# Second layer: causal product by running sums of K-V outer products per token instead of masked scores, normalisations on ACT

### Which function is being tuned?

```python
def _feature(x):
    return jnp.where(x > 0, x + 1.0, jnp.exp(x))
...
        Q = _feature(proj(Wq))
        K = _feature(proj(Wk))
        V = proj(Wv)
        Z = 1.0 / (jnp.einsum('bhtd,bhtd->bht', Q, jnp.cumsum(K, axis=1)) + EPS)
        unnorm = _causal_dot_product(Q, K, V)   # out[t] = Q[t] @ sum_{s<=t} K[s]^T V[s]
        out = unnorm * Z[..., None]
        out = out.transpose(0, 2, 1, 3).reshape(b, t, H * DH)
        return out @ Wo + bo
...
        P = jnp.einsum('bsd,dr->bsr', x, U1)
        H = jax.nn.gelu(jnp.einsum('bsr,rf->bsf', P, V1) + b1)
        Q = jnp.einsum('bsf,fr->bsr', H, U2)
        return jnp.einsum('bsr,rd->bsd', Q, V2) + b2
...
    x = x + L0_attn(xn) + L0_ffn(xn)
    xn = _layernorm(x, axis=-1)
    x = x + L1_attn(xn) + L1_ffn(xn)
```

### Which lines change?

Instead of scores, each token's outer product of K and V is written out (16 heads x 8 x 8 = 1,024 elements) by GpSimd, summed over the earlier tokens by a matmul with the causal mask (and with ones over the sequence's first tile), multiplied by Q on VectorE straight from PSUM, and folded over the eight rows of a head in three additions. The denominator is a scan, a product and a sum. ACT does the normalisations (scale and bias) that VectorE did, and the loops are unrolled with VectorE's root calculation spread between the other work. The last eight tiles' gathers are moved between the outer products. Core of the diff (added lines; the old functions taken out are those shown above):

```diff
+        KV = xg_flat.rearrange("p (q c) -> p q c", q=GT)
...
+        EX, RE, *FE = [xn_flat[:, 1024 * i:1024 * i + 1024].rearrange("p (f c) -> p f c", f=2) for i in range(4)]
...
+        prod = toep2[:, :].rearrange("p (q c) -> p q c", q=GT)
+        by4 = big[:, 0:2048].rearrange("p (q c) -> p q c", q=GT)
+        by2 = big[:, 2048:3072].rearrange("p (q c) -> p q c", q=GT)
+        by1 = big[:, 3072:3584].rearrange("p (q c) -> p q c", q=GT)
+        attn = big[:, 3584:4096]
...
+        pair = [psum[:, 1024 * i:1024 * i + 1024] for i in (1, 2)]
...
+            def outer(n, q):
+                pool.wait_ge(s_f_ready, 2 * n + q // 2 + 1)
+                if n:
+                    pool.wait_ge(s_cum_done, GT * (n - 1) + (q | 1) + 1)
+                else:
+                    pool.wait_ge(s_xc_ready, GROUPS)
+                cols = slice(P * q, P * q + P)
+                shape = [P, DH, H, DH]
+                pool.tensor_tensor(KV[:, q, :].rearrange("p (d h e) -> p d h e", d=DH, h=H),
+                                   FE[n % 2][:, 1, cols].rearrange("p (d h a) -> p d h a", d=DH, a=1).broadcast_to(shape),
+                                   V[n % 2][:, cols].rearrange("p (a h e) -> p a h e", a=1, h=H).broadcast_to(shape), ALU.mult).then_inc(s_kv_ready, 1)
+            for t in range(TILES - 2 * GT):
+                gather(t)
+            outer(0, 0)
+            outer(0, 1)
+            base(2)
+            outer(0, 2)
+            outer(0, 3)
+            for n in range(1, GROUPS):
+                if n <= 4:
+                    for t in range(2):
+                        gather(TILES - 2 * GT + 2 * (n - 1) + t)
+                outer(n, 0)
+                outer(n, 1)
+                biases(n - 1)
+                if n + 2 < GROUPS:
+                    base(n + 2)
+                outer(n, 2)
+                outer(n, 3)
+            biases(GROUPS - 1)
...
+            def running(g, q):
+                pe.wait_ge(s_kv_ready, GT * g + q + 1)
+                if GT * g + q > 1:
+                    pe.wait_ge(s_prod_ready, GT * g + q - 1)
+                for w in range(2):
+                    cols = slice(512 * w, 512 * w + 512)
+                    last = mm(pair[q % 2][:, cols], causal[:, :], KV[:, q, cols], start=True, stop=q % 2 == 0)
                 if q % 2:
+                    for w in range(2):
+                        cols = slice(512 * w, 512 * w + 512)
+                        last = mm(pair[1][:, cols], ones_sq[:, :], KV[:, q - 1, cols], start=False, stop=True)
+                last.then_inc(s_cum_done, 1)
...
+            for n in range(GROUPS + 1):
+                g = n - 1
+                if n < GROUPS:
+                    turned_rows(n)
+                    pe.wait_ge(s_n_T, n + 1)
+                    projected(n, 0)
+                    projected(n, 1)
+                if g > 0:
+                    attended(g - 1)
+                if g >= 0:
+                    running(g, 2)
+                if g > 0:
+                    combined(g - 1)
+                if n < GROUPS:
+                    low_rank(n)
+                    projected(n, 2)
+                    projected(n, 3)
+                if g >= 0:
+                    running(g, 3)
+                if n < GROUPS:
+                    pe.wait_ge(s_pt_ready, n + 1)
                     for c in range(FC):
+                        hidden_rows(n, c)
+                    running(n, 0)
+                    back_rank(n)
+                    running(n, 1)
+            attended(GROUPS - 1)
+            combined(GROUPS - 1)
...
+            def evicted(n, q):
+                act.wait_ge(s_a_done, 2 * GT * n + q + 1)
+                if n:
+                    act.wait_ge(s_f_ready, 2 * (n - 1) + q // 2 + 1)
+                cols = slice(P * q, P * q + P)
+                qk = bank[q % 2][:, 0:2 * P].rearrange("p (f c) -> p f c", f=2)
+                nc.scalar.activation(EX[:, :, cols], qk, ACT.Exp)
+                nc.scalar.activation(RE[:, :, cols], qk, ACT.Relu)
+                copy(V[n % 2][:, cols], bank[q % 2][:, 2 * P:3 * P]).then_inc(s_a_free, 1)
+            def scaled(m, ahead):
+                act.wait_ge(s_norm_ready, m)
+                for q in range(GT):
+                    nc.scalar.activation(xn[:, m % 2, q, :], x_all[:, GT * m + q, :], ACT.Identity, scale=rstd12[:, q:q + 1],
+                                         bias=nmr[:, q:q + 1]).then_inc(s_n_ready, 1)
+                for g in ahead:
+                    at = GT * (1 + g - ahead[0])
+                    for q in range(GT):
+                        t = GT * g + q
+                        last = nc.scalar.activation(y_all[:, t, :], y_all[:, t, :], ACT.Identity, scale=rstd12[:, at + q:at + q + 1],
+                                                    bias=nmr[:, at + q:at + q + 1])
+                    last.then_inc(s_yn_ready, 1)
...
+            def feature(n, i):
+                dve.wait_ge(s_a_free, 2 * GT * n + 2 * i + 2)
+                cols = slice(2 * P * i, 2 * P * i + 2 * P)
+                v.scalar_tensor_tensor(out=FE[n % 2][:, :, cols], in0=EX[:, :, cols], scalar=1.0, in1=RE[:, :, cols],
+                                       op0=ALU.min, op1=ALU.add).then_inc(s_f_ready, 1)
+            def read_out(g, q):
+                dve.wait_ge(s_cum_done, GT * g + q + 1)
+                dve.wait_ge(s_f_ready, 2 * g + 2)
+                v.tensor_tensor(prod[:, q, :].rearrange("p (c e) -> p c e", e=DH), pair[q % 2].rearrange("p (c e) -> p c e", e=DH),
+                                FE[g % 2][:, 0, P * q:P * q + P].rearrange("p (c a) -> p c a", a=1).broadcast_to([P, P, DH]),
+                                ALU.mult).then_inc(s_prod_ready, 1)
+            def fold4(g, i):
+                dve.wait_ge(s_prod_ready, GT * g + 2 * i + 2)
+                at = slice(2 * i, 2 * i + 2)
+                v.tensor_tensor(by4[:, at, :], prod[:, at, 0:512], prod[:, at, 512:1024], ALU.add).then_inc(s_by4_ready, 1)
+            def fold2(g):
+                dve.wait_ge(s_by4_ready, 2 * g + 2)
+                v.tensor_tensor(by2, by4[:, :, 0:256], by4[:, :, 256:512], ALU.add).then_inc(s_by2_ready, 1)
+            def fold1(g):
+                dve.wait_ge(s_by2_ready, g + 1)
+                v.tensor_tensor(by1, by2[:, :, 0:128], by2[:, :, 128:256], ALU.add).then_inc(s_by1_ready, 1)
+            def key_sums(g):
+                dve.wait_ge(s_f_ready, 2 * g + 2)
+                v.tensor_tensor_scan(cumK, scan_mask[:, :], FE[g % 2][:, 1, :], 0.0, ALU.mult, ALU.add).then_inc(s_cumk_ready, 1)
+            def weigh(g):
+                dve.wait_ge(s_cumk_ready, g + 1)
+                v.tensor_tensor(denprod, FE[g % 2][:, 0, :], cumK, ALU.mult).then_inc(s_denprod_ready, 1)
+            def denominator(g):
+                dve.wait_ge(s_denprod_ready, g + 1)
+                v.tensor_reduce(z[:, :, :], denprod.rearrange("p (q d h) -> p q h d", q=GT, d=DH), AXX, ALU.add).then_inc(s_den_ready, 1)
+            def guard(g):
                 dve.wait_ge(s_den_ready, g + 1)
+                v.tensor_scalar(z[:, :, :], z[:, :, :], 1e-6, None, ALU.add).then_inc(s_eps_added, 1)
+            def invert(g):
+                dve.wait_ge(s_eps_added, g + 1)
+                v.reciprocal(z[:, :, :], z[:, :, :]).then_inc(s_z_ready, 1)
+            def attention(g):
+                dve.wait_ge(s_z_ready, g + 1)
+                dve.wait_ge(s_by1_ready, g + 1)
+                shape = [P, GT * H, DH]
+                v.tensor_tensor(attn.rearrange("p (c e) -> p c e", e=DH), big[:, 3072:3584].rearrange("p (c e) -> p c e", e=DH),
+                                z[:, :, :].rearrange("p q (h a) -> p (q h) a", a=1).broadcast_to(shape), ALU.mult).then_inc(s_attn_ready, 1)
+            def delivered(g):
                 dve.wait_ge(s_y_done, g + 1)
                 dve.wait_ge(s_bias_ready, g + 2)
+                if g > 1:
+                    dve.wait_ge(s_out_stored[g % 2], 16 * (g // 2))
+                v.tensor_tensor(yo[g % 2].rearrange("p (q d) -> p q d", q=GT), bank[6][:, :].rearrange("p (q d) -> p q d", q=GT),
+                                x_all[:, GT * g:GT * g + GT, :], ALU.add).then_inc(s_out_ready, 1)
...
+            for g in range(GROUPS):
+                n, m = g + 1, g + 2
+                front, norm = n < GROUPS, m < GROUPS
+                ahead = (m + 2,) if m + 2 < GROUPS else ()
+                w = GT + GT * len(ahead)
+                read_out(g, 0)
+                if norm:
+                    dve.wait_ge(s_base_ready, m - 1)
+                    outputs(m, 0)
+                read_out(g, 1)
+                if norm:
+                    dve.wait_ge(s_x_added, 2 * m + 1)
+                    outputs(m, 1)
+                if front:
+                    feature(n, 0)
+                if norm:
+                    collected(m, ahead)
+                fold4(g, 0)
+                if norm:
+                    spread_of(m, w)
+                read_out(g, 2)
```

(216 more changed lines are left out.)

307 lines of the change are left out of this document (67 added, 240 removed).

### Where does the old version spend its time?

One profiled execution on the slowest core, in us unless ns is written; L12 is line 12 of the kernel. 1 busy time (PEld: TensorE's weight loads), 2 busy tenths in 40 slices (PEclk: granted clock), 3 DMA queues, 4 the chain that ended last, 5 costly groups with the idle time before them and its releaser, 6 DMA issues.

```text
span 597.9 us, 13562 instructions
## 1 busy us (share of the span) xinstructions
PE 508.7 (85%) x3828; PEld 391.8 (66%) x3829; DVE 413.1 (69%) x1350; ACT 271.8 (45%) x601; POOL 263.9 (44%) x313
## 2 busy tenths in 40 slices
PE   2899986523999999999956459899999999999996
PEld 2899982322899999999934324466666656566655
DVE  5988104200368888888853685989899999997673
ACT  0326763312666666666512145154443535354520
POOL 6110777775055555555545778652523030400000
PEclk9999987975999999999978768699999999999999
DMA  7998116915611222222269111110100000000000
GB/s 178 254 300 242 54 49 200 335 54 166 208 55 57 68 69 74 70 66 75 65 197 295 44 53 46 36 37 19 37 18 18 0 18 0 18 0 19 1 18 19
DMA packets 75279, 52.74 MB, mean 88 GB/s; under 512 B 10480, under 2 KB 71792, under 8 KB 75248
## 3 DMA queue, kind: packets, MB, share of 16 engines
q1 hardware_dynamic: 64960, 37.67, 22.0%
q0 software_dynamic: 4096, 8.40, 4.7%
q10 hardware_dynamic: 6192, 6.29, 3.2%
HBM read 35.37 MB, written 16.97 MB: 88 GB/s over the span
## 4 chain that ended last, share of the span: by engine, by line
PE 49%; POOL 17%; DVE 16%; issue 9%; DMA 6%; DVEq 1%; SPq 1%; POOLq 0%; ACT 0%; ACTq 0%
PE bank L696 11%; PE bank L685 10%; POOL slots_in L462 10%; PE bank L756 8%; POOL w_sb L511 6%; PE bank L743 5%; DMA xt<-slots_in 2%; DVE toep L1290 2%; DVE big L1325 2%; DVE mid L1290 2%; DVE x_all L1262 2%; PE bank L678 1%; PE bank L591 1%; DVE stats L1012 1%; DMA x_all<-in_x 1%
## 5 line engine op out<-in xcount | busy, mean ns | idle before, releaser
L462 POOL DMA_INDIRECT slots_in<-xn_all,pos x64 | 62.8, 981 | 38.6 <-DVE pos L1154 19.4
L685 PE MATMUL bank<-xT,mid 128*128 128x256 f32 x320 | 78.0, 388 | 1.2 <-ACT mid L911 1.2
L696 PEld LDWEIGHTS bank<-w_sb,mid 128*128 128x128 f32 x640 | 77.6, 192 | 2.0
L696 PE MATMUL bank<-w_sb,mid 128*128 x640 | 77.7, 275 | 0.0
L511 POOL DMA_INDIRECT w_sb<-slots_out,pos x64 | 61.8, 966 | 27.1 <-issue 17.8
L920 ACT ACTIVATE mid<-bank,b_sb 128x256 f32<-128x256 f32 x160 | 62.8, 474 | 10.4 <-issue 6.6
L685 PEld LDWEIGHTS bank<-xT,mid 128*128 128x128 f32 x320 | 59.2, 195 | 8.3 <-issue 1.6
L483 POOL TENSOR_TENSOR mid<-mid,etab 128x256 f32<-128x256 f32 x40 | 32.1, 802 | 61.7 <-DVE mid L1235 58.2
L569 PE MATMUL bank<-big 128*128 128x128 f32 (+5 forms) x224 | 45.9, 288 | 12.8 <-POOL big L412 11.8
L1290 DVE TENSOR_TENSOR mid<-bank,causal 128x512 f32<-128x512 f32 x64 | 39.7, 682 | 9.9 <-PE bank L743 9.0
L1227 DVE TENSOR_TENSOR res<-bank,xb 128x256 f32<-128x256 f32 x40 | 16.5, 421 | 42.0 <-PE bank L696 41.6
(11 more groups left out here) (208 smaller groups left out, 1092.2 us busy)
## 6 DMA issues: line engine op xcount, KB each, us to landing
big<-impulse_responses SPq DMA_DIRECT2D x3, 2048.0 KB, 9.5
slots_in<-zero_sb SPq DMA_DIRECT2D x1, 5120.0 KB, 23.4
xt<-slots_in SPq DMA_DIRECT2D x40, 128.0 KB, 2.2
slots_out<-mid SPq DMA_DIRECT2D x40, 128.0 KB, 2.0
w_sb<-in_w SPq DMA_DIRECT2D x8, 512.0 KB, 8.7
toep<-impulse_responses SPq DMA_DIRECT2D x2, 2048.0 KB, 11.7
toep<-impulse_responses ACTq DMA_DIRECT2D x2, 2048.0 KB, 9.7
x_all<-in_x SPq DMA_DIRECT2D x4, 512.0 KB, 6.3
```

Source lines behind the costliest of these rows:

```text
L462: pool.indirect_dma_start(out=slots_in.ap(), out_offset=bass.IndirectOffsetOnAxis(ap=pos[:, k, t:t + 1], axis=0), in_=xn_all[:, t, :], in_ ...
L685: last = mm(bank[2 * p + c // 2][:, MW * (c % 2):MW * (c % 2) + MW], w1s[:, p, P * c:P * c + P], xT[:, p, :], start=True, stop=True)
L696: last = mm(bank[4 + p][:, P * q:P * q + P], hT[:, p, c, P * q:P * q + P], w2_sb[:, bass.ds(e, 1), c, :].rearrange("p a d -> p (a d)"), st ...
```

### How fast was the old version?

| | |
|---|---|
| time, median of 3 runs | 599.18 us (598.98 to 599.9) |
| span of the profiled execution | 597.9 us |
| TensorE busy | 508.7 us (85%) |
| VectorE busy | 413.1 us (69%) |
| ScalarE (ACT) busy | 271.8 us (45%) |
| GpSimd (POOL) busy | 263.9 us (44%) |

### Did it help?

Slower: a run takes 1.7% more time than it did.

The changed kernel takes 609.49 us (608.91 to 610.63, 4 runs) against 599.33 us: 1.017 times the time before, interval 1.0152 to 1.0189. It is 1.7% slower, clear of the noise.

A forecast was written before the change was run, and what follows sets the result against it. Bound: 22 to 24 us of work on each of TensorE and VectorE per group. First product near 384, then groups of 27, five of 24.5, 21 and 13, tail 7: 575 us in the trace, 576 timed, range 557 to 594.

The forecast's parts named there:

- The late start: Start of second layer: first outer product waits behind 48 gathers at 1.27 us, ending near 378; first product read near 384.
- 24.5 us a group, the engines side by side: Full second-layer groups: 22 to 24 us of work on each of TensorE and VectorE, GpSimd at most 20, about 24.5 together.
- the last two with the tail: End of second layer: 21 and 13 us for the two groups without normalisation or front, then a tail of 7.
- Roots interleaved, so better overlapped: Second-layer groups: work on TensorE and VectorE overlaps better since the roots are interleaved, giving about 24.5 us a group.
- 27 us for the first group: First group of the second layer, after the first product is read near 384 us: 27 us, against 24.5 for the next five.
- The other side, at 604 us: Second layer: feature, GpSimd outer product, running sum, read-out close into a chain; group 29.5 us, kernel 604; slower given 0.09.
- The rival: Root steps in second-layer groups: slow from their place between large operations in VectorE's order, not from GpSimd; no chance given.

### Why was the prediction wrong?

The main cause of the measured outcome: the changed kernel begins the second layer 19 us later, because 48 gathers stand on GpSimd ahead of its first outer product, and wins back only 8 us in the layer, because VectorE's operations with two SBUF inputs wait for GpSimd's outer products and additions. The prediction had counted the first of these and put the second at nothing. With 16 of the gathers moved behind the first outer product the kernel took 592.8 us in place of 609.5; with the outer products cut to an eighth, and nothing else changed, it took 581.4 us. Either one alone makes it faster than the 599.3 us before; both together cost more than the change brings.

- *The late start.* The prediction had the first product read near 384 us, by 48 gathers of 1.27 us; it was read at 385.25. This step held.
- *24.5 us a group, the engines side by side.* This is the step that failed. The prediction added up 22 to 24 us of work on each of TensorE and VectorE and let GpSimd's 20 us run beside them at no cost. The work was rightly sized: with the outer products cut to an eighth, a full group took 22.0 to 23.9 us. But VectorE and GpSimd do not run side by side: a full group took 27.7. The root's 66 small steps took 53 us in the trace (from 365 us on) where 0.17 us each, as before, would be 11; with the outer products cut to an eighth the same steps took 21. Cutting the outer products gave back 28.1 of the 33.5 us by which 576 us was missed.
- *Where the 33 us lie.* From the first product read to the end the trace has 223.8 us for a forecast of 190.5: 12.6 more in the first group, 14.3 in the next five, 6.4 in the last two with the tail. With the outer products cut to an eighth the first group took 30.3 us and the next five 113.6 (forecast 122.5), and VectorE's busy time fell by 8.9 us in the first and by 27.9 in the five; so the waits explain most of the first miss and all of the second. The last two groups with the tail took 51.0 us there, for 47.4 in the change and a forecast of 41: that miss has another cause, which no run looked for.
- *Roots interleaved, so better overlapped.* The opposite came out. Before, the root's steps ran back to back at 0.2 us apart while GpSimd was idle or gathering; spread out, they stand beside GpSimd's outer products and additions and wait for one of them: in the full group shown, six of the eleven steps took 0.71 to 1.89 us, and only the five others 0.15 to 0.27. The six ended within 0.05 us of an addition or an outer product of GpSimd; with each outer product cut into four instructions they mostly took 0.50 to 0.59 us beside these, instead of 1.9, and the kernel took 604.1 us.
- *27 us for the first group.* It took 39.6. GpSimd's base addition for the group after next waits for ACT's normalisation, which stands in ACT's order behind a copy that waits for the first running sums, and VectorE stood idle 7.06 us for that addition. With the normalisation ahead of the copy, the first group took 35.0 us and the kernel 605.2; part of the gain turned into a new wait, a fold of 8.0 us in place of 1.2.
- *The other side, at 604 us,* was a loop across the engines (feature, outer product, running sum, read-out) that closes on itself at 29.5 us a group. The direction was right, the mechanism was not: in a full group VectorE has no idle time (busy 27.46 of 27.74 us), and what was added is waits inside its instructions, which the profile counts as busy.

The rival, that the small steps are slow by their place in VectorE's order, falls: that order was the same in the runs with outer products cut in four and to an eighth, and the steps' time followed GpSimd's instructions (0.50 to 0.59 us beside the short ones, 1.9 beside the long). What stays open is why an operation of VectorE mostly gets in after one GpSimd instruction and sometimes only after several. The traces show where the three longest such waits ended (8.70, 8.01 and 4.22 us): each time at the one place where GpSimd's row of outer products and additions pauses, for 0.08 us, because an addition needs the result of the one before it.

### What carries over to other kernels?

Before moving elementwise work to GpSimd, count which of VectorE's operations in the same stretch read two SBUF tensors (or are tensor_scalar or copies between SBUF tensors): here they and GpSimd's operations took turns, and a step of 0.17 us took up to 1.96 beside outer products of 2 to 3 us. The trace before already had a sign of it: four copies of VectorE took 0.62 us beside a gather (397.23) and 1.72 beside an addition of GpSimd (456.17). Steps in a stretch where GpSimd was idle or only issued DMAs kept their 0.15 to 0.17 us, so small dependent steps may be better kept together there; no run tried that in the changed kernel. The products with one operand in PSUM did not wait (1.18 to 1.23 us in all 32). Work in GpSimd's queue also has a place in order: a long row of gathers ahead of the first product delayed this layer by 19 us, and 16 of them, moved behind it, fitted into GpSimd's later idle time: the full groups kept their 27.7 to 28.1 us.

### What was not expected of the hardware?

- VectorE's waits for GpSimd do not show as idle time but as longer instructions: 0.17 us became up to 1.96 us for a root's step in the change (4.22 once, with the outer products cut in four), and 0.68 us became 8.70 for a product in the run with later gathers.
- The granted clock of TensorE was 1.00 in a full group before and is 0.88 now. Of the four running sums with the causal mask in the full group shown, two took 1.88 us at a granted clock of 1.00, and the two others, at 469.44 and 476.17 us, 3.68 and 3.60 at 0.53, so mostly at 1.2 of 2.4 GHz. TensorE had just been idle before both: 0.77 us ahead of the matmuls in front of the first, 2.05 us ahead of the second. It did not set the time of a full group, since VectorE had no idle time there.

```profile
462.39 1.88 PE L789 MATMUL psum<-xg_all,causal 128*128 128x512 f32 x4
...
469.44 3.68 PE L789 MATMUL psum<-xg_all,causal 128*128 128x512 f32 x4
...
476.17 3.60 PE L789 MATMUL psum<-xg_all,causal 128*128 128x512 f32 x4 [2.05 <-DVE toep L1264]
```
